# The end of a graph build written out as one sequence per engine, with second buffers for group 14

**Profiler page.** How to read it: one execution, slowest core, us unless ns; L and a number is a source line. 1 busy time by engine, 2 the same in 40 slices (tenths; PEclk the granted TensorE clock), 3 DMA queues, 4 the chain that set the end, 5 groups by cost and what they waited for, 6 DMA issues and landing times.

```text
span 2264.3 us, 40197 instructions
## 1 busy us (share of the span) xinstructions
PE 1608.9 (71%) x12173; PEld 1339.2 (59%) x12236; DVE 1606.5 (71%) x7023; ACT 1152.7 (51%) x2215; POOL 1367.0 (60%) x1420
## 2 busy tenths in 40 slices
PE   4757777776786547888886856654887875777765
PEld 3424454454454547777775756554877765777765
DVE  2768899998999755888865554544687876577775
ACT  4776777777775016556642212112555543555553
POOL 3033433433443677777755777777777777777773
PEclk9878887887877555666655555555565555555555
DMA  9999999999996121222211222222222222222211
GB/s 359 412 418 352 412 415 411 409 406 406 412 407 236 26 36 29 34 37 36 36 25 31 36 36 34 36 36 35 31 36 37 36 34 37 32 35 36 36 33 23
DMA packets 95060, 337.54 MB, mean 149 GB/s; under 512 B 27597, under 2 KB 39885, under 8 KB 61870
## 3 DMA queue, kind: packets, MB, share of 16 engines
q1 hardware_dynamic: 50688, 281.86, 30.7%
q0 software_dynamic: 43840, 48.49, 13.7%
q10 hardware_dynamic: 302, 4.55, 0.7%
HBM read 321.38 MB, written 13.40 MB: 148 GB/s over the span
## 4 chain that ended last, share of the span: by engine, by line
POOL 35%; DMA 16%; issue 16%; PE 14%; DVE 14%; ACT 5%; DVEq 0%; POOLq 0%; ACTq 0%; SPq 0%
POOL adjq L585 19%; POOL arena L585 15%; DMA adjq<-adj 14%; PE ps L816 8%; ACT arena L1035 2%; ACT arena L1064 2%; PE ps L661 2%; PE ps L757 1%; PE ps L675 1%; DVE arena L1419 1%; DVE arena L1573 1%; ACT arena L1047 1%; DMA adjq<-table,arena 1%; PE ps L796 1%; DMA table<-tab 1%
## 5 line engine op out<-in xcount | busy, mean ns | idle before, releaser
L585 POOL DMA_INDIRECT arena<-table,arena x682 | 680.0, 997 | 615.8 <-DVE arena L1451 291.0
L585 POOL DMA_INDIRECT adjq<-table,arena x688 | 669.3, 973 | 247.5 <-issue 207.2
L1035 ACT ACTIVATE arena<-adjq 128x2048 bf16<-128x2048 int32 x256 | 488.8, 1909 | 182.9 <-DMA adjq<-adj 168.1
L816 PE MATMUL ps<-adjq,arena 128*128 128x66 f32 x1968 | 427.2, 419 | 138.5 <-ACT arena L1064 81.8
L816 PEld LDWEIGHTS ps<-adjq,arena 128*128 128x128 f32 x1968 | 418.8, 329 | 146.3 <-ACT arena L1064 87.1
L816 PE MATMUL ps<-arena 128*128 128x66 f32 x1836 | 338.3, 372 | 89.6 <-ACT arena L1064 46.0
L816 PEld LDWEIGHTS ps<-arena 128*128 128x128 f32 x1836 | 331.4, 284 | 96.4 <-ACT arena L1064 49.6
L1560 DVE TENSOR_SCALAR arena<-arena 128x128 bf16<-128x128 bf16 x1536 | 374.5, 279 | 3.8 <-issue 3.7
L1064 ACT ACTIVATE arena<-arena 128x128 f32<-128x128 bf16 x1152 | 341.6, 387 | 4.5
L757 PE MATMUL ps<-arena 128*128 128x512 bf16 (+2 forms) x1729 | 304.6, 346 | 14.0 <-issue 13.4
L1047 ACT ACTIVATE arena<-ps 128x1024 bf16<-128x1024 bf16 (+1 forms) x150 | 140.5, 988 | 287.6 <-PE ps L881 285.1
(11 more groups left out here) (194 smaller groups left out, 2076.2 us busy)
## 6 DMA issues: line engine op xcount, KB each, us to landing
adjq<-adj SPq DMA_DIRECT2D x256, 1024.0 KB, 8.6
table<-tab SPq DMA_DIRECT2D x80, 138.0 KB, 3.0
adjq<-table,arena POOLq DMA_INDIRECT x688
arena<-table,arena POOLq DMA_INDIRECT x682
arena<-x_turned ACTq DMA_DIRECT2D x1, 2048.0 KB, 17.6
nodes<-x ACTq DMA_DIRECT2D x1, 2048.0 KB, 24.4
result<-nodes SPq DMA_DIRECT2D x16, 128.0 KB, 2.0
w<-weights ACTq DMA_DIRECT2D x1, 346.8 KB
```

Source lines behind the costliest of these rows:

```text
L585: pool.indirect_dma_start(feat_of(l, g, g % 4)[:, e, :], None, rows, bass.IndirectOffsetOnAxis(ap=idx[:, at:at + 1], axis=0)).then_inc(gat ...
L816: mm = pe.matmul(ps[:, 6, k * TC:(k + 1) * TC], row(j), edges(e), start=first, stop=last)
L1035: act.activation(ab[:, b, r * QC:(r + 1) * QC], adjq[:, r, :], ACT.Copy, accum_out=rs[:, bass.ds(t, 1), r]).then_inc(converted, 1)
```

**Old kernel.**

| what | value |
|---|---|
| time, median of 3 runs | 2266.63 us (2264.47 to 2272.19) |
| profiled execution: its own time, its span | 2266.06 us, 2264.3 us |
| busy share PE, DVE, ACT, POOL | 71%, 71%, 51%, 60% |
| last quarter of the matrix landed | 713.19 us |
| first gather behind the wait for the whole layer 1 table | 834.13 us |
| granted clock of TensorE, 660 to 720 us | 0.74 to 0.83 of full speed |
| granted clock of TensorE, 740 to 840 us | 0.50 |
| DVE busy in 20 us, from 700, 720, 740, 760, 780, 800 us | 17.8, 18.3, 17.2, 14.1, 7.8, 10.3 us |

**Task.**

```python
def _gat_layer(h, adj_mask, W_l, lw, lb, a):          # inside layer L0, twice
    Wh = h @ W_l
    u, v, c = Wh @ L1 @ a, Wh @ L2 @ a, lb @ a
    e = jax.nn.leaky_relu(u + v.T + c, negative_slope=0.2)
    att = jax.nn.softmax(jnp.where(adj_mask, e, NEG_INF), axis=1)
    return jax.nn.elu(att @ Wh)
...
x = _layernorm(x + _L0_gnn_ref(x, adj, ...))           # two GAT layers and an MLP
x = _layernorm(x + _L1_gnn_ref(x, adj, ...))           # mean over the neighbours
x = _layernorm(x + _L2_gnn_ref(x, adj, ...))           # GAT
x = _layernorm(x + _L3_gnn_ref(x, adj, ...))           # GAT
```

**Patch.** The last turns of the loop, from turn 15 on, are replaced on TensorE, ScalarE and VectorE by one sequence of calls written out for each. Group 14 gets row matrices and scaled features of its own, in the memory of the bf16 tile, and odd groups of layer 0 get slot masks of their own. The bases of the lists move to another PSUM bank.

```diff
+        other_q = w[:, WT:WT + NE * SLOTS // 2].bitcast(BF16)...
+        freed = arena[:, 0:N]
+        other_rows = freed[:, 0:BODY.npair * P]
...
+        other_fs = freed[:, BODY.npair * P:BODY.npair * P + BODY.chunks * TC]...
-        BASE_AT = UT * SLOTS * 3
+        BASE_AT = NE * LW + 1
...
+        OTHER = NGR - 2
+        def scaled_of(g):
+            return other_fs if g == OTHER else fs0
+        def slots_of(l, g):
+            return other_q if l == 0 and g % 2 else q
...
# TensorE: sums_of, slots_and_rows, own_of, projected are the loop's steps as functions
-                for g in range(TURNS):
+                for g in range(NGR - 1):
...
+                a, b = NGR - 2, NGR - 1
+                t = b * UT
+                fold_tile(t + 1)
+                list_base(a)
+                turn(1, b - 5, (b - 5) % 2, Sparse)
+                projected(b - 5, b - 3)
+                fold_tile(t + 2)
+                list_rows(a, 0)
+                list_rows(a, 1)
+                sums_of(b - 3)
+                slots_and_rows(b - 2)
+                fold_tile(t + 3)
+                own_of(b - 2)
+                turn(1, b - 4, (b - 4) % 2, Sparse)
+                list_base(b)
+                projected(b - 4, b - 2)
+                list_rows(b, 0)
+                list_rows(b, 1)
+                sums_of(b - 2)
...
+                slots_and_rows(a)
+                own_of(a)
+                turn(1, b - 3, (b - 3) % 2, Sparse)
+                projected(b - 3, a)
+                sums_of(a)
+                turn(1, b - 2, (b - 2) % 2, Sparse)
+                slots_and_rows(b)
+                own_of(b)
+                projected(b - 2, b)
+                sums_of(b)
+                for g in (a, b):
+                    turn(1, g, g % 2, Sparse)
+                    projected(g, b)
...
# VectorE, indices(g): the masks are taken from slots_of(0, g)
-                if g > 0:
-                    dve.wait_ge(q_ready, g)
+                if g > 1:
+                    dve.wait_ge(q_ready, g - 1)
...
# VectorE, first_rows(g)
-                if g > 0:
+                if 0 < g < OTHER:
                     dve.wait_ge(sum_mm, g)
+                if g > OTHER:
+                    dve.wait_ge(sum_mm, g - 1)
...
+            def last_lists():
...
+                code_keys(t, 0, 0)
+                sorted_of(a)
+                summed(0, b - 4)
...
+                matrices(a, 1, t + 2)
+                take_products(1, b - 5, Sparse, True)
+                post_first(0, b - 4)
+                indices(a, t + 2)
+                first_rows(b - 2)
+                cut_diagonal(t + 3, 1)
+                edge_scores(0, b - 2, (b - 2) // 2, (b - 2) % 2)
+                code_keys(t + 2, 2, 0)
+                scored_slots(b - 2)
+                summed(0, b - 3)
+                post_first(0, b - 3)
+                code_keys(t + 3, 3, 1)
+                decoded(b)
+                sorted_of(b)
+                self_scores(0, b - 2)
+                edge_inputs(0, b - 2, (b - 2) % 2)
+                based(b)
+                matrices(b, 0, NT)
+                edges_weighted(b - 2)
+                matrices(b, 1, NT)
+                take_products(1, b - 4, Sparse, True)
+                indices(b, NT)
+                judged()
+                first_rows(a)
+                edge_scores(0, a, a // 2, a % 2)
+                flagged()
+                scored_slots(a)
+                summed(0, b - 2)
+                self_scores(0, a)
+                edge_inputs(0, a, a % 2)
+                post_first(0, b - 2)
+                edges_weighted(a)
+                take_products(1, b - 3, Sparse, True)
+                first_rows(b)
+                edge_scores(0, b, b // 2, b % 2)
+                scored_slots(b)
+                edge_inputs(0, b, b % 2)
+                scaled(b, b % 2)
+                summed(0, a)
+                self_scores(0, b)
+                post_first(0, a)
+                self_weights(0, b)
+                take_products(1, b - 2, Sparse, True)
+                summed(0, b)
+                take_products(1, a, Sparse, True)
+                post_first(0, b)
+                take_products(1, b, Sparse, True)
```

More of the change, by code:

```diff
@@ L269, in build @@
         yi = take(UT, I32)
+        other_q = w[:, WT:WT + NE * SLOTS // 2].bitcast(BF16).rearrange("p (e s) -> p e s", s=SLOTS)
+        freed = arena[:, 0:N]
+        other_rows = freed[:, 0:BODY.npair * P]
+        other_rows_f = other_rows.rearrange("p (e i) -> p e i", i=P)
+        other_rows_b = other_rows.bitcast(BF16).rearrange("p (e i h) -> p e i h", i=P, h=2)[:, :, :, 1]
+        other_fs = freed[:, BODY.npair * P:BODY.npair * P + BODY.chunks * TC].rearrange("p (e c) -> p e c", c=TC)
         ps = ctx.enter_context(nc.psum_tensor("ps", [P, 8, 512], F32))
@@ L765, in list_base @@
                     pe.wait_ge(lists_ready, g)
-                pe.matmul(ps[:, OWN_BANK, BASE_AT:BASE_AT + UT], below, deg4, start=True, stop=False)
+                pe.matmul(ps[:, ROWS_BANK, BASE_AT:BASE_AT + UT], below, deg4, start=True, stop=False)
                 for k in range(UT - 1):
-                    mm = pe.matmul(ps[:, OWN_BANK, BASE_AT:BASE_AT + UT], ones, degz[:, k:k + UT],
+                    mm = pe.matmul(ps[:, ROWS_BANK, BASE_AT:BASE_AT + UT], ones, degz[:, k:k + UT],
                                    start=False, stop=(k == UT - 2))
                 if form_of(g) is HEAD:
-                    o = ps[:, OWN_BANK, BASE_AT + UT:BASE_AT + 2 * UT]
+                    o = ps[:, ROWS_BANK, BASE_AT + UT:BASE_AT + 2 * UT]
                     pe.matmul(o, below, new4, start=True, stop=False)
@@ L833, in build_and_first_layer, with sums_of, slots_and_rows, own_of @@
                     first_product(f)
-                for g in range(TURNS):
+                def sums_of(g):
+                    pe.wait_ge(fs_ready, g + 1)
+                    if g > 0:
+                        pe.wait_ge(epi_done, g)
+                    sums(form_of(g), lambda j: own_row(g, j, other_rows_f if g == OTHER else rows0f, rest_rows_f),
+                         lambda e: scaled_of(g)[:, e, :])
+                def slots_and_rows(g):
+                    pe.wait_ge(st_ready, g + 1)
+                    pe.wait_ge(q_ready, g + 1)
+                    slot_values(form_of(g), lambda j: own_row(g, j, other_rows_b if g == OTHER else rows0b, rest_rows_b), OWN_BANK)
+                def own_of(g):
+                    pe.wait_ge(um_ready, g + 1)
+                    own_to_edges(form_of(g), lambda j: matrix(g, j))
+                def projected(g, own_before):
+                    pe.wait_ge(edge_in, own_before + 1)
+                    product(1, g, g % 2, Sparse)
+                for g in range(NGR - 1):
                     lists, scored, added, turned = g - 1, g - 2, g - 3, g - 5
@@ L845, in build_and_first_layer @@
                     if has(added):
[L846 to L849, removed]
+                        sums_of(added)
                     if has(lists):
@@ L855, in build_and_first_layer @@
                     if has(scored):
-                        pe.wait_ge(st_ready, scored + 1)
-                        pe.wait_ge(q_ready, scored + 1)
-                        slot_values(form_of(scored), lambda j: own_row(scored, j, rows0b, rest_rows_b), OWN_BANK)
+                        slots_and_rows(scored)
                     fold_tile(g * UT + 4)
                     if has(scored):
[L861 to L865, removed]
+                        own_of(scored)
+                a, b = NGR - 2, NGR - 1
[17 more added lines that the diff above has]
+                sums_of(b - 2)
+                pe.wait_ge(bad_ready, 1)
+                pe.matmul(ps[:, ROWS_BANK, NE * LW:NE * LW + 1], ones, badn, start=True, stop=True).then_inc(bad_mm, 1)
+                slots_and_rows(a)
[11 more added lines that the diff above has]
+                    projected(g, b)
             def sparse(l):
@@ L1125, in build_and_first_layer, with nodes_in, nodes_out @@
                         put(1, out_of, out_of % 2, Sparse)
+                a, b = NGR - 2, NGR - 1
+                def nodes_in(g):
+                    put(1, g, g % 2, Sparse)
+                def nodes_out(g):
+                    take_turned(1, g, g % 2, Sparse)
+                convert_tile(NT - 2)
+                nodes_out(b - 5)
+                self_exp_of(0, b - 3)
+                edge_exp_of(0, b - 3)
+                elu_exp_of(0, b - 4, Sparse)
+                convert_tile(NT - 1)
+                nodes_in(b - 4)
+                elu_exp_of(0, b - 3, Sparse)
+                nodes_in(b - 3)
+                nodes_out(b - 4)
+                self_exp_of(0, b - 2)
+                edge_exp_of(0, b - 2)
+                elu_exp_of(0, b - 2, Sparse)
+                self_exp_of(0, a)
+                edge_exp_of(0, a)
+                nodes_out(b - 3)
+                nodes_in(b - 2)
+                nodes_out(b - 2)
```

(81 more changed lines are left out.)

**After the run.** About level: a run takes 0.26% less time than it did.

| what | before | with the change |
|---|---|---|
| median of 20 runs | 2270.71 us (2264.47 to 2274.13) | 2264.66 us (2258.68 to 2269.29) |
| ratio to before, 95% interval | 1 | 0.9974 (0.9968 to 0.9981) |
| profiled execution: own time, span | 2266.06, 2264.3 us | 2264.50, 2262.8 us |

The change is faster by 0.26%, about 5.9 us (0.0026 x 2270.7). The profiled execution of before lies 4.6 us under the median of its 20 runs, so the two traces show a smaller difference than the medians do.

The account below looks back on a forecast made before the run. Bound by VectorE, nearly full until about 759 us, then by group 15's chain of indices, gathers, scores, sums, projection and store. 2266.6 less 7.5 is about 2259; with a possible clock gain, 2258 us, range 2251 to 2264.

Parts of the forecast that it names:

- VectorE's order and the one mask bound this stretch: From the last tile (713.19 us) to 834.13 us: VectorE nearly full until about 759 us; one mask held until group 14's edge scores.
- the first gather of group 15 would start near 761 us: Layer 1 build: a second mask lets group 15's indices follow at once, so its gathers begin near 761 us, 9 us earlier.
- The 2 us put down for waits on TensorE: VectorE ahead of group 15's first gather: 2 us added to 759 us for waits on TensorE in the new order.
- the early gathers of group 14 are worth nothing by themselves: GpSimd: that group 14's gathers start much earlier was claimed to bring nothing by itself.
- the data of group 15 would come near 787.5 us: End of group 15's gathers on GpSimd: their data near 787.5 us instead of 796.80 us.
- TensorE's sums of group 14 would give 2 us back: TensorE runs group 14's sums, 9.92 us, just before group 15's slot values, which come near 790.5 us, 2 us late.
- the 27 us from group 15's sums to the first gather behind the whole table would stay: Tail of the build: the 27 us from group 15's sums (807.18 us before) to the gather at 834.13 us stay.
- a higher clock might add a few us: TensorE: a somewhat higher clock could add a few us to the gain, so 2258 was said instead of about 2259.
- 7.5 of them from the chain: Chain through group 15: its sums start about 7.5 us before 807.18 us, and layers 1 to 4 shift as a whole.

**Why the gain was smaller than predicted.**

The main cause of the gain is that group 15's indices no longer wait for group 14's edge scores, so that group 15's gathers start about 9 us earlier. With the second slot mask alone in the kernel before, the indices moved up and all else as it was, the first gather started at 761.57 us instead of 770.25 and the time fell by 0.39% (0.9961, 0.9949 to 0.9973). The whole change did not do better, 0.26%.

- That VectorE's order and the one mask bound this stretch, and that the first gather of group 15 would start near 761 us: right. It started at 761.47 us. The 2 us put down for waits on TensorE were there: VectorE stood still for 1.58 us until 723.68 us, behind the sums of group 12, and little else.
- That the early gathers of group 14 are worth nothing by themselves: right in so far as the mask alone, with those gathers as late as before, gave the whole gain. With the mask taken back from the change it still gained 0.18% (0.9973 to 0.9992), but of the 4.3 us by which the first gather of group 15 then came earlier after the last tile, 3.5 came from the order, which puts group 15's indices right behind group 14's edge scores, and only 0.7 from edge scores that came earlier.
- That the data of group 15 would come near 787.5 us: this step failed. It took over the time of the gathers from before, 22.91 us from the first to the last start. They took 26.06 us, and the edge scores started at 791.15 us. The change put the row matrices of both group 14 and group 15, operations of 3.2 us with two inputs in SBUF, into the stretch in which GpSimd issues these gathers; before, one of the two fell into it, and the gather that met it took 3.06 us. A gather that meets such an operation waits for its end: 3.63 and 3.91 us instead of 0.94. With group 15's matrices written by operations with one tensor input the long gather in their place went away (at most 1.07 us) and the 17 gathers took 23.25 us; with two more operations of two SBUF inputs added they took 29.83 us. It is the second SBUF input, and not the length, that decides whether a gather is held: of the gathers that began at least 0.15 us into a tensor-tensor operation of 128x256 and 0.25 us or more before its end, all 83 took 1.06 to 1.09 us where both inputs lay in SBUF, and all 27 took 0.94 or 0.95 us where one lay in PSUM. The Trainium skill, page "SBUF — State Buffer", section "SBUF: two separate sides", says that VectorE and GpSimd share a port pair that is locked for a whole instruction, by a VectorE operation with two SBUF inputs among others (these only against a GpSimd instruction that reads SBUF), and that the loser is blocked. The traces agree: the gather begun at 779.57 us ended at 783.48, 0.82 us after the operation that ended at 782.66.
- That TensorE's sums of group 14 would give 2 us back: this did not happen. They ended at 787.39 us and the turn behind them at 788.86, as forecast within 2 us, but the slot values waited for the late gathers until 792.31 us. One loss hid the other.
- That the 27 us from group 15's sums to the first gather behind the whole table would stay: this step failed too. They became 29.8 us (801.38 to 831.17). Up to the start of the last store it was 23.8 us, as before (23.5); the store landed in 5.69 us instead of 3.23, and in 5.60 us when the change was run again. The 3.23 us are from the only profile of the kernel before, so whether they are usual there is not shown. The cause of the late landing is not settled: its last nine packets start as a 16 KB packet of the instruction queue ends, but no run moved that queue's packets.
- That a higher clock might add a few us: it did not. The granted clock was 0.50 from 760 to 800 us, before and after.
- The sum: 8.6 us were forecast (2266.63 to 2258), 7.5 of them from the chain, and 5.9 were measured. In the traces, counted from the last tile, the sums of group 15 moved up by 6.5 us for the 7.5 forecast, and the gather behind the store by 3.6. So the store's landing cost the forecast more than the long gathers, whose 3.1 us were largely covered by the 2 us allowed for TensorE. The measured 2264.66 us lies just above the range of 2251 to 2264, also because before came out at 2270.71 us over 20 runs where the forecast began from 2266.63 us; that is 4.1 of the 6.7 us between 2258 and the measured time.

So the mechanism of the gain was right, and two terms of the sum were mis-sized: the gathers (26.06 us for 22.91), with the cause shown, and the tail behind the sums (29.8 for 27), with the cause open. The 2 us for TensorE and the 1 us for the clock did not come.

**What to carry to other kernels.**

When work on VectorE is moved, ask not only what it waits for but which gathers of GpSimd it will now meet: a long operation with two SBUF inputs can hold up a gather for nearly its own length (2.7 and 3.0 us by operations of 3.2), even where VectorE has time to spare. Here the same matrices, written by shorter operations with a scalar and one tensor, took 4.67 us instead of 3.22 and still made the kernel faster, 0.9937 for 0.9974 of before, though only 2.7 of these 8 us are the gathers'. Of a change with many parts, try the smallest part that cuts the chain first: one extra mask and one call moved gave all that the whole rewriting gave.

**What the runs showed of the hardware.**

- A gather issued by GpSimd while VectorE runs a tensor-tensor operation of 3.2 us on SBUF ended 0.81 to 0.82 us after that operation, in all of three consecutive ones: one gather got through per operation.
- With one of the two inputs in PSUM the gather was not held: 0.94 or 0.95 us for all 27 that began under a 128x256 tensor-tensor operation, for 1.06 to 1.09 us of the 83 with both inputs in SBUF.
- Gathers were hardly held beside 23 operations with one tensor input and a scalar per partition, 4.67 us in all: 0.94 to 1.07 us each.
- VectorE carried out a branch at 825.4 us while the operation ahead of it in its program ran from 824.86 to 828.08 us: an operation put ahead of a branch did not delay it.
- The last store of a table, 138 KB, landed in 2.05 to 5.69 us depending on the program: 5.69 and 5.60 us in two profiles of the same kernel, 2.05 us in a variant that differed by two operations of VectorE. That is as much as the differences studied here, and it can hide or double them.
